# A token stage rewritten: VectorE's second operand in PSUM, V spread by DMA, groups written out

## The chip, the cores and the metric

The kernel runs on one core of a Trainium2 chip. The metric is the device time of one launch in microseconds, as the median of several runs. The engines are TensorE (PE in the profile; its weight loads are PEld), VectorE (DVE), ScalarE (ACT), GpSimd (POOL) and SyncE (SP, which here only issues DMAs).

## The reference

One layer of a tower: a token mixer, then a state-space mixer with residual and layer norm, then a gated feed-forward part with residual and layer norm. The change touches the token mixer alone:

```
A  = -exp(inv_A_real) + 1j*A_imag          # (256, 64): 256 tokens h, 64 states n
dtA = A * exp(log_dt)[:, None]
Ct = B * C / (1 - dtA/2) * dt              # C is the input x, (8, 256, 64) complex
dA = (1 + dtA/2) / (1 - dtA/2)
V  = exp(log(dA)[:, :, None] * l)          # l = 0..511, that is dA to the power l
K  = 2 * einsum('chn,hnl->chl', Ct, V).real   # (8, 256, 512), what the next stage reads
```

## The kernel before

The program runs in blocks one after another: `phase_token` (the formula above), `phase_decays`, the mixer, the feed-forward part. All engines meet between two blocks, so the first block's end moves everything behind it. The token block is the first 190 us of 2170.

**How the work is tiled.** A power l (0 to 511) is split as l = b + 32 q with 32 low powers b and 16 high ones q. `V` holds dA^b, `Q` holds the coefficient times dA^(32 q); both are complex, with real and imaginary part as separate planes, states and the two halves of the tokens on the partitions. The 256 tokens are handled as 16 groups of 16 (`GR`), each group in two halves of 8 (`HG`).

**Head of the block (lines 189 to 354).** SP loads the parameters, then `w_bc`, then x. VectorE works out the coefficients in a chain of 128-wide instructions, each waiting for the one before, then `pw`, dA to the powers 2^0 to 2^8, one squaring after the other (four instructions each, lines 342 to 346). Then two engines grow their tables by doubling with the helper `grow` (lines 251 to 257: four products, a subtraction, an addition): VectorE grows `V` in five levels (128, 256, 512, 1024, 2048 elements wide), GpSimd grows `Q` in five levels (128, 256 and three times 512). In both, every product and sum reads two operands in SBUF. GpSimd first makes `w2lo` (line 265), which only the next block needs.

**The groups (lines 203 to 428).** For group n:

- ScalarE copies the group's part of `Q` into `Qs` so that both halves of the partitions hold it (`spread_q`, line 210, two instructions) and its part of `V` into `Vs` with the signs of a complex product (`spread_v`, line 218, four instructions);
- the products T = x times `Qs` are four instructions 128x1024 a group: three on VectorE (line 363), one on GpSimd (line 286). That GpSimd makes a quarter of the products is so before and after;
- TensorE multiplies `Vs` with T into `tok_ps` (`sums`, line 404, 64 matmuls a group in two halves of 32), ScalarE copies that to `Y` (line 239), TensorE transposes it into `tok_pt` (line 421, four instructions), VectorE transposes blocks of it into `X2` (line 378), ScalarE rounds it to `hhi` (line 234), GpSimd subtracts to get `hlo` (line 297).

Buffers of T, `Vs`, `Qs`, `Y`, `X2` and the PSUM tiles are there twice, one for even and one for odd groups. Each engine has its order written out by hand in a `step`: VectorE makes the first half's two products of group n+2, transposes group n-1, makes the second half's product of group n+2; TensorE sums group n+1, then transposes group n; ScalarE spreads Q of group n+2, rounds group n-2, copies Y of group n, spreads V of group n+2; GpSimd subtracts group n-2, then makes its product of group n+2. `pairs` runs these steps as a loop over pairs of groups, with the first and last written out. Semaphores between the engines count instructions.

Of the kernel before, what the change touches and what calls it, by code (L numbers as in the profile page):

```python
# [91 lines left out]
def phase_token(nc, d, g):  # L92

    with ExitStack() as ctx:
# [9 lines left out]
        PAIRS = HH // GR  # L106
        QSTEPS = 6 * 5
        POW = 9
        x = sb("x", [P, H, NB])
        par = sb("tok_par", [P, 5, HH])  # L110
        w = sb("tok_w", [P, 8, HH])
        pw = sb("tok_pow", [P, POW, 2, HH])
        V = sb("V", [P, 2, HH, LB])
        Q = sb("Q", [P, 2, HH, A_LO, A_HI])
        tq = sb("tok_tq", [P, 2, HH * A_LO])
        Vs = sb("Vs", [P, 2, 2, GR, LB])
        Qs = sb("Qs", [P, 2, 2, GR, A_LO * A_HI])
# [9 lines left out]
        s_inx = sem("tok_inx")  # L127
        s_ident = sem("tok_ident")
# [20 lines left out]
        def group(i, k):  # L149

            return i * 2 + k

        def tokens(i, k):

            return i * GR + (GR * (k // 2) + HH * (k % 2))

        def there(i, k):
            return not isinstance(i, int) or 0 <= group(i, k) < 2 * PAIRS

        def pairs(eng, step):  # L160

            step(0, 0)
            step(0, 1)
            with eng.Fori(1, PAIRS - 1) as i:
                step(i, 0)
                step(i, 1)
            step(PAIRS - 1, 0)
            step(PAIRS - 1, 1)
            step(PAIRS, 0)
            step(PAIRS, 1)  # L170

        def of_group(t, i, k):

            return t.rearrange("p k (c h) -> p k c h", c=NB)[:, :, :, bass.ds(tokens(i, k), GR)]

        def of_half_tokens(i, k):

            return bass.ds(i * GR + GR * (k // 2), GR)

        def of_half(i, k, half):  # L180

            return (bass.ds(tokens(i, k) + HG * half, HG), [P, HG, A_LO * A_HI, NB],
                    lambda r: Qs[:, k % 2, r, HG * half:HG * half + HG, :].unsqueeze(3))

        @block.sync
        def _(sp):
            for half in range(2):
                rows = slice(64 * half, 64 * half + 64)
                sp.dma_start(par[rows, 0, :], d["log_dt"][HH * half:HH * half + HH].partition_broadcast(64)).then_inc(s_in, 16)
            sp.dma_start(par[:, 1:5, :], d["tokpar"]).then_inc(s_in, 16)  # L190
            sp.dma_start(g.stage[:], d["w_bc"]).then_inc(s_bcw, 16)
            sp.dma_start(x[:], d["x"]).then_inc(s_inx, 16)
            sp.dma_start(g.ident[:], d["ident"]).then_inc(s_ident, 16)

        @block.scalar
        def _(act):
            act.wait_ge(s_in, 48)
            nc.scalar.activation(W(0), par[:, 0, :], ACT.Exp).then_inc(s_exp, 1)
            nc.scalar.activation(W(1), par[:, 1, :], ACT.Exp).then_inc(s_exp, 1)
            act.wait_ge(s_bcw, 16)  # L200
            nc.scalar.activation(g.w2hi[:], g.stage[:], ACT.Copy).then_inc(s_bchi, 1)

            def spread_q(i, k):

                n, slot = group(i, k), k % 2
                wait(act, s_T, n * 3 - 3)
                wait(act, s_Tp, n - 1)
                for rows in (slice(0, 64), slice(64, 128)):
                    q = Q[64 * slot:64 * slot + 64, :, of_half_tokens(i, k)]
                    nc.scalar.activation(Qs[rows, slot], q.rearrange("p r h a b -> p r h (a b)"), ACT.Copy).then_inc(s_qs, 1)  # L210

            def spread_v(i, k):

                n, slot = group(i, k), k % 2
                wait(act, s_mm, n * 2 - 2)
                for rows, part, src, sign in ((slice(0, 64), 0, 0, 1.0), (slice(64, 128), 0, 1, -1.0),
                                              (slice(0, 64), 1, 1, -1.0), (slice(64, 128), 1, 0, -1.0)):
                    nc.scalar.activation(Vs[rows, slot, part], V[64 * slot:64 * slot + 64, src, of_half_tokens(i, k), :],
                                         ACT.Copy, scale=sign).then_inc(s_vs, 1)

            act.wait_ge(s_v, 1)
            act.wait_ge(s_q, QSTEPS)
            for k in range(2):
                spread_q(0, k)
            for k in range(2):
                spread_v(0, k)

            def step(i, k):
                n = group(i, k)
                if there(i, k + 2):  # L230
                    spread_q(i, k + 2)
                if there(i, k - 2):
                    act.wait_ge(s_x2, n - 1)
                    nc.scalar.activation(of_group(g.hhi[:], i, k - 2), X2[:, k % 2].rearrange("p h k c -> p k c h"),
                                         ACT.Copy).then_inc(s_hi, 1)
                if there(i, k):
                    act.wait_ge(s_mm, n * 2 + 2)
                    wait(act, s_tr, n - 1)
                    nc.scalar.activation(Y[:, k % 2], ps[k % 2][:], ACT.Copy).then_inc(s_y, 1)
                if there(i, k + 2):  # L240
                    spread_v(i, k + 2)

            pairs(act, step)

        def grow(tt, s, start, t, re, im, out_re, out_im, m, wait_for):

            dims = [int(v) for v in re.shape[1:]]
            size = dims[0] * (dims[1] if len(dims) > 1 else 1)
            t0, t1 = [t[:, i, 0:size].rearrange("p (h b) -> p h b", h=dims[0]) for i in range(2)]
            r, i = [pw[:, m, q, :].unsqueeze(2).to_broadcast([P] + dims) for q in range(2)]  # L250
            tt(out_re, re, r, ALU.mult).then_inc(s, 1)
            tt(t0, im, i, ALU.mult).then_inc(s, 1)
            tt(out_im, im, r, ALU.mult).then_inc(s, 1)
            tt(t1, re, i, ALU.mult).then_inc(s, 1)
            wait_for(start + 4)
            tt(out_re, out_re, t0, ALU.subtract).then_inc(s, 1)
            tt(out_im, out_im, t1, ALU.add).then_inc(s, 1)
            wait_for(start + 6)
            return start + 6

        @block.gpsimd
        def _(pool):
            tt = nc.gpsimd.tensor_tensor
            pool.wait_ge(s_bchi, 1)
            tt(g.w2lo[:], g.stage[:], g.w2hi[:].bitcast(F32), ALU.subtract).then_inc(s_bclo, 1)
            pool.wait_ge(s_pow, 1)
# [14 lines left out]
            def product(i, k):  # L281
                n = group(i, k)
                pool.wait_ge(s_qs, n * 2 + 2)
                wait(pool, s_mm, n * 2 - 2)
                h, src, q = of_half(i, k, 1)
                tt(T[:, 2 * (k % 2) + 1, 1], x[:, h, :].unsqueeze(2).to_broadcast(src), q(1).to_broadcast(src),
                   ALU.mult).then_inc(s_Tp, 1)

            pool.wait_ge(s_inx, 16)
            product(0, 0)  # L290
            product(0, 1)

            def step(i, k):
                if there(i, k - 2) and not (isinstance(i, int) and group(i, k) == 2 * PAIRS + 1):
                    n = group(i, k)
                    pool.wait_ge(s_hi, n - 1)
                    tt(of_group(g.hlo[:], i, k - 2), X2[:, k % 2].rearrange("p h k c -> p k c h"),
                       of_group(g.hhi[:].bitcast(F32), i, k - 2), ALU.subtract).then_inc(s_lo, 1)
                if there(i, k + 2):
                    product(i, k + 2)  # L300

            pairs(pool, step)

        @block.vector
        def _(dve):
# [9 lines left out]
            stt = nc.vector.scalar_tensor_tensor  # L315
            dve.wait_ge(s_exp, 2)
# [17 lines left out]
            after(tt(Q[:, 1, :, 0, 0], W(1), W(0), ALU.mult))  # L334

# [1136 lines left out]
```

## Time and profile before

| | us |
|---|---|
| median of 3 runs | 2172.44 |
| lowest and highest | 2171.55, 2173.84 |
| the profiled execution's own time | 2171.62 |
| its span (first to last instruction) | 2169.9 |

The profiled execution is 0.82 us faster than the median, and lies 1.72 us above its own span. Over the span TensorE is busy 89%, VectorE 71%, ScalarE 32%, GpSimd 30%, with a mean granted TensorE clock of 0.965 of full speed. In the profile a row of the timeline gives the start in us from the span's start, the duration, engine, line, operation and tiles. Where instructions of one engine overlap (the end of one and the start of the next), the distance between two starts is what an instruction costs in a row of them.

### The profile page before, as it was taken

The numbers are of one execution on the slowest core, as the hardware profiler recorded it, in microseconds if no ns is written. First come the engines' busy times: TensorE is split into PE (matmuls) and PEld (weight loads), VectorE is DVE, ScalarE is ACT, GpSimd is POOL, SyncE is SP. The second block draws the span as 40 slices with busy tenths as digits, with TensorE's granted clock in tenths as the row PEclk, the third lists the DMA queues.
The fourth block names the chain that finished last, engine by engine and source line by source line (L and its number), as shares of the span: only waits on it lengthen the run. The fifth ranks groups of instructions, "written<-read, shape, count | busy, mean of one in ns | idle before, by whom it ended". The sixth has DMA issues, their size and how long they took to land. (4 is left out here: it accounts for less than half of the span.)

```text
span 2169.9 us, 36809 instructions
## 1 busy us (share of the span) xinstructions
PE 1923.6 (89%) x12980; PEld 1519.9 (70%) x12980; DVE 1532.2 (71%) x2192; ACT 695.2 (32%) x1138; POOL 641.4 (30%) x394
## 2 busy tenths in 40 slices
PE   0367799999999999999999999999859999999995
PEld 0245677777777777777777777777658888888884
DVE  8995788788788788788788788788663333333335
ACT  0474533233233233233233233233142221111212
POOL 6774133233233233233233233233330000000000
PEclk9967999999999999999999999999969999999997
DMA  1000211111111111111111111111000000000002
GB/s 39 1 0 12 70 58 49 34 54 50 35 50 54 35 50 54 35 48 56 35 47 57 35 45 58 34 45 40 15 20 29 30 29 20 19 19 29 29 0 78
DMA packets 46764, 81.09 MB, mean 37 GB/s; under 512 B 14720, under 2 KB 15616, under 8 KB 46592
## 3 DMA queue, kind: packets, MB, share of 16 engines
q1 hardware_dynamic: 46720, 80.51, 11.9%
q8 instruction: 27, 0.44, 0.1%
q14 instruction: 17, 0.14, 0.0%
HBM read 74.72 MB, written 5.77 MB: 37 GB/s over the span
## 5 line engine op out<-in xcount | busy, mean ns | idle before, releaser
L910 POOL TENSOR_TENSOR M<-Z,G 128x512 f32<-128x512 f32 x128 | 164.7, 1287 | 865.1 <-DVE Z L845 865.1
L864 DVE SCALAR_TENSOR_TENSOR cv<-ph,par_j,cv 128x506 f32<-128x506 f32 (+2 forms) x384 | 285.1, 742 | 14.0 <-ACT cv L805 4.9
L889 DVE TENSOR_TENSOR acc<-acc,po 128x512 f32<-128x512 f32 x256 | 171.6, 686 | 121.9 <-PE po L973 121.9
L818 ACT ACTIVATE hs<-cv 128x512 f32<-128x512 f32 x128 | 81.0, 633 | 442.5 <-DVE cv L864 442.5
L434 PE MATMUL pg<-hhi,whi 128*128 128x512 f32 x512 | 211.8, 414 | 0.0
L434 PE MATMUL ph<-hhi,whi 128*128 128x512 f32 x512 | 207.8, 406 | 3.7 <-DVE wlo L829 3.7
L1259 DVE TENSOR_TENSOR f_y<-f_sg,f_pu 128x512 f32<-128x512 f32 x64 | 44.0, 688 | 233.9 <-PE f_pu L434 233.9
L805 ACT ACTIVATE cv<-ph,par_j 128x512 f32<-128x512 f32 x128 | 98.7, 771 | 328.9 <-PE ph L434 328.8
L973 PE MATMUL po<-w2hi,ye 128*128 128x512 f32 x512 | 174.2, 421 | 31.0 <-DVE acc L889 29.5
L434 PE MATMUL ph<-hhi,wlo 128*128 128x512 f32 x512 | 201.3, 393 | 0.0
L434 PE MATMUL ph<-hlo,whi 128*128 128x512 f32 x512 | 200.9, 392 | 0.0
L434 PE MATMUL pg<-hhi,wlo 128*128 128x512 f32 x512 | 200.4, 391 | 0.0
L434 PE MATMUL pg<-hlo,whi 128*128 128x512 f32 x512 | 199.4, 389 | 0.0
L916 POOL TENSOR_TENSOR sqa<-sqa,sq 128x512 f32<-128x512 f32 x128 | 195.0, 1523 | 2.1 <-ACT sq L798 2.1
L845 DVE TENSOR_TENSOR_SCAN Z<-dec,one 128x512 f32<-128x512 f32 x128 | 156.8, 1225 | 16.9
L1274 POOL TENSOR_TENSOR flo<-stage,fhi 128x1024 fp32r<-128x1024 f32 x15 | 36.1, 2404 | 427.8 <-ACT fhi L1217 427.8
L973 PE MATMUL po<-w2hi,yo 128*128 128x512 f32 x512 | 161.6, 397 | 0.0
L404 PE MATMUL tok_ps<-T,Vs 128*32 128x128 f32 x1024 | 52.8, 375 | 118.5 <-DVE T L363 117.8
L1266 DVE TENSOR_TENSOR acc<-acc,f_po 128x512 f32<-128x512 f32 x128 | 88.1, 688 | 86.2 <-PE f_po L1313 86.2
L973 PEld LDWEIGHTS po<-w2hi,ye 128*128 128x128 f32 x512 | 86.6, 188 | 74.5 <-DVE acc L889 56.4
L849 DVE TENSOR_TENSOR Hdt<-trY,dtz_j 128x512 f32<-128x512 f32 x128 | 86.9, 679 | 67.3 <-PE trY L942 67.3
L404 PEld LDWEIGHTS tok_ps<-T,Vs 128*32 128x32 f32 x1024 | 39.7, 150 | 129.7 <-issue 103.6
(217 smaller groups left out, 4344.7 us busy)
## 6 DMA issues: line engine op xcount, KB each, us to landing
dec<-decay SPq DMA_DIRECT2D x256, 128.0 KB, 2.9
stage<-in_w_mix SPq DMA_DIRECT2D x32, 516.0 KB, 4.1
wost<-in_w_out SPq DMA_DIRECT2D x16, 512.0 KB, 4.8
stage<-in_w_ffn SPq DMA_DIRECT2D x16, 512.0 KB, 3.5
f_wost<-in_w_down SPq DMA_DIRECT2D x8, 512.0 KB, 3.6
out<-acc SPq DMA_DIRECT2D x4, 1024.0 KB, 4.3
x<-in_x SPq DMA_DIRECT2D x1, 1024.0 KB, 6.2
dtz<-packed SPq DMA_DIRECT2D x1, 1024.0 KB, 5.2
```

The costliest lines, as they stand in the source:

```text
L404: mm = nc.tensor.matmul(ps[slot][32 * q:32 * q + 32, at // 4, :], Vs[:, slot, r, at, :], T[:, 2 * slot + half, r, m].rearrange("p a c -> p ...
L434: mm = nc.tensor.matmul(out, w_of(w, k), h_of(h, k), start=(k == 0 and n == 0), stop=(k == KE - 1 and n == 2))
L805: nc.scalar.activation(flat(cv[:]), ph[k % 2][:], ACT.Identity, bias=par[:, k // NT, 4:5], scale=par[:, k // NT, 3:4]).then_inc(s["cv0"], 1)
L818: nc.scalar.activation(hs[:, k % 2, :], flat(cv[:]), ACT.Silu).then_inc(s["hs"], 1)
L845: nc.vector.tensor_tensor_scan(Z[:].rearrange("p h c l -> p (h c l)"), dec[:, v % 2, :], one[:].rearrange("p n l -> p (n l)"), 0.0, ALU.mu ...
L849: tt(Hdt[:, v % 2], tr.rearrange("p (c h d) -> p c h d", c=CP, h=2), dtz[:, jv % 2, 0, v % NT, :].rearrange("p (h c) -> p c h", h=2).unsqu ...
L864: stt(cv[:, :, late:], projected[:, :, 0:H - late], par[:, k // NT, tap:tap + 1], cv[:, :, late:], ALU.mult, ALU.add).then_inc(s["conv"], 1)
L889: tt(g.acc[:, n, :], g.acc[:, n, :], po[n % 2][:], ALU.add).then_inc(s["acc"], 1)
L910: tt(M[:], Z[:], g.G[:, CP * (v % NT):CP * (v % NT) + CP, :].unsqueeze(1).to_broadcast([P, 2, CP, CHUNK]), ALU.mult).then_inc(s["M"], 1)
L916: tt(g.sqa[:, u % NT, :], g.sqa[:, u % NT, :], sq[:], ALU.add).then_inc(s["sqa"], 1)
L973: mm = nc.tensor.matmul(po[n % 2][:], y_of(kk, a)[:, cols], b[:, tile, :], start=(tile == 0 and a == 0 and b is wohi), stop=(tile == 1 and ...
L1266: tt(g.acc[:, n, :], g.acc[:, n, :], po[n % 4][:], ALU.add).then_inc(s["acc"], 1)
```

## The change

`phase_token` is written anew; nothing else of the program changes.

- **Operands in PSUM.** ScalarE writes the group's Q into `qp`, two PSUM tiles, and VectorE's products read it there, x staying in SBUF. A second, smaller copy `Qp` in SBUF (the quarter that GpSimd needs) takes two more ScalarE instructions of 64x128. For the growth of `V`, ScalarE copies the powers to PSUM (`pwp`), and VectorE's temporary `tv` lies in PSUM as well, one buffer now instead of two, which adds a wait to each level. GpSimd grows `Q` as before, in SBUF.
- **Signs.** GpSimd negates the lower half of x once, and ScalarE makes a third plane of Q, the negated imaginary part, in three instructions as Q's levels come ready. The signs in the V spread go.
- **V by DMA.** `spread_v` leaves ScalarE: SP issues four DMAs of 128 KB a group, from `V` to `Vs` in SBUF, which has three slots now.
- **Order.** x is loaded ahead of `w_bc`; `w2lo` is made behind GpSimd's first two products. The powers take three instructions a squaring instead of four, and two memsets of `V` move to the block's start.
- **No loop.** The steps are written out for all 16 groups; their order on each engine stays, without ScalarE's `spread_v`.

```diff
-        Q = sb("Q", [P, 2, HH, A_LO, A_HI])
+        Q = sb("Q", [P, 3, HH, A_LO, A_HI])
-        Vs = sb("Vs", [P, 2, 2, GR, LB])
-        Qs = sb("Qs", [P, 2, 2, GR, A_LO * A_HI])
+        Vs = sb("Vs", [P, VSLOTS, 2, GR, LB])
+        Qp = sb("Qp", [P, 2, HG, A_LO * A_HI])
...
+            pwp = early.enter_context(nc.psum_tensor("tok_pwp", [P, VPOW + 1, 2, HH], F32))
+            tv = early.enter_context(nc.psum_tensor("tok_tv", [P, HH * LB // 2], F32))
+        qp = [ctx.enter_context(nc.psum_tensor(f"tok_qp{i}", [P, 2, GR, A_LO * A_HI], F32)) for i in range(2)]
...
+            sp.wait_ge(s_v, 1)
+            for n in range(GROUPS):
+                slot = n % VSLOTS
+                wait(sp, s_mm, 2 * (n - VSLOTS) + 2)
+                for rows, part, src in ((slice(0, 64), 0, 0), (slice(64, 128), 0, 1),
+                                        (slice(0, 64), 1, 1), (slice(64, 128), 1, 0)):
+                    sp.dma_start(Vs[rows, slot, part], V[64 * (n % 2):64 * (n % 2) + 64, src, half_tokens(n), :]).then_inc(s_vs[slot], 16)
...
+            for m in range(VPOW):
+                act.wait_ge(s_pw, m + 1)
+                nc.scalar.activation(pwp[:, m], pw[:, m], ACT.Copy).then_inc(s_pwp, 1)
...
-                    nc.scalar.activation(Qs[rows, slot], q.rearrange("p r h a b -> p r h (a b)"), ACT.Copy).then_inc(s_qs, 1)
+                for rows, last in ((slice(0, 64), 2), (slice(64, 128), 1)):
+                    nc.scalar.activation(qp[slot][rows], q[:, 0:last + 1:last, half_tokens(n), :], ACT.Copy).then_inc(s_qs, 1)
+                for rows, last in ((slice(0, 64), 2), (slice(64, 128), 1)):
+                    nc.scalar.activation(Qp[rows, slot], q[:, last, at + HG:at + GR, :], ACT.Copy).then_inc(s_qs, 1)
...
+            for part, (lo, hi) in enumerate(((0, 2), (2, 3), (3, 4))):
+                act.wait_ge(s_q, QSTEPS - 12 + 6 * part)
+                nc.scalar.activation(Q[:, 2, :, :, lo:hi], Q[:, 1, :, :, lo:hi], ACT.Copy, scale=-1.0).then_inc(s_qneg, 1)
...
+            nc.gpsimd.tensor_scalar(x[64:128], x[64:128], -1.0, None, ALU.mult).then_inc(s_negx, 1)
...
+                tt(w[:, 4:6, :], pw[:, m - 1], pw[:, m - 1], ALU.mult).then_inc(s_dv, 1)
+                stt(pw[:, m, 1, :], re, 2.0, im, ALU.mult, ALU.mult).then_inc(s_dv, 1)
...
+                tt(out_re, re, r, ALU.mult).then_inc(s_dv, 1)
+                tt(t, im, i, ALU.mult).then_inc(s_dv, 1)
+                tt(out_im, im, r, ALU.mult).then_inc(s_dv, 1)
+                chain[0] += 3
+                dve.wait_ge(s_dv, chain[0])
+                after(tt(out_re, out_re, t, ALU.subtract))
+                after(tt(t, re, i, ALU.mult))
+                after(tt(out_im, out_im, t, ALU.add))
...
+                    q = qp[n % 2][:, r, HG * half:HG * half + HG, :].unsqueeze(3).to_broadcast([P, HG, A_LO * A_HI, NB])
+                    tt(T[:, slot, r], x_of(n, half), q, ALU.mult).then_inc(s_T, 1)
```

## Rows read from the trace of the kernel before

**Rows 1.** Windows growth, groups, tail: PE, PEld, DVE, ACT, POOL busy; PEclk, DMA, GB/s.
```profile
24.10:78.20 54.10, 0.00 (x0) 0.00 (x0) 53.70 (x31) 0.00 (x0) 51.20 (x30) 1.00 0.00 0
78.20:182.60 104.40, 64.18 (x1048) 47.87 (x1048) 102.97 (x63) 80.66 (x124) 72.72 (x28) 0.72 0.00 1
182.60:190.20 7.60, 3.84 (x40) 2.88 (x40) 3.48 (x5) 4.28 (x6) 4.57 (x3) 0.50 0.00 0
```

**Rows 2.** Timeline of VectorE and GpSimd, narrow windows in one pair of groups.
```profile
153.60 0.70 DVE L378 STREAM_TRANSPOSE X<-tok_pt 128x512 f32<-128x512 f32 x1
155.34 1.21 DVE L363 TENSOR_TENSOR T<-x,Qs 128x1024 f32<-128x1024 f32 x1
156.47 2.55 DVE L363 TENSOR_TENSOR T<-x,Qs 128x1024 f32<-128x1024 f32 x1
155.73 2.21 POOL L297 TENSOR_TENSOR hlo<-X,hhi 128x512 f32 x1 [3.14 <-ACT hhi L234]
157.90 2.93 POOL L286 TENSOR_TENSOR T<-x,Qs 128x1024 f32<-128x1024 f32 x1
167.21 0.70 DVE L378 STREAM_TRANSPOSE X<-tok_pt 128x512 f32<-128x512 f32 x1
```

**Rows 3.** Mixer stage: all of line 849 (ns min/median/max), then timeline at 281.6.
```profile
L849 DVE TENSOR_TENSOR Hdt<-trY,dtz_j x128: 665/668/692, 259.6 to 1544.6; 128x512 f32<-128x512 f32 x128
281.65 0.67 DVE L849 TENSOR_TENSOR Hdt<-trY,dtz_j 128x512 f32<-128x512 f32 x1
282.23 1.42 DVE L856 TENSOR_TENSOR ye<-y,ye 128x512 fp32r<-128x512 f32 x1
281.81 1.29 POOL L910 TENSOR_TENSOR M<-Z,G 128x512 f32<-128x512 f32 x1 [4.84 <-DVE Z L845]
```

**Rows 4.** Timeline of the last level of growth, VectorE and GpSimd.
```profile
61.05 3.40 DVE L252 TENSOR_TENSOR T<-V,tok_pow 128x2048 f32<-128x2048 f32 x1
58.94 3.36 POOL L252 TENSOR_TENSOR tok_tq<-Q,tok_pow 128x512 f32<-128x512 f32 x1
62.26 3.37 POOL L253 TENSOR_TENSOR Q<-Q,tok_pow 128x512 f32<-128x512 f32 x1
```

**Rows 5.** Timeline of one squaring of the powers on VectorE, start to next start.
```profile
15.17 0.29 DVE L342 TENSOR_TENSOR tok_w<-tok_pow 128x128 f32<-128x128 f32 x1
15.38 0.28 DVE L343 TENSOR_TENSOR tok_w<-tok_pow 128x128 f32<-128x128 f32 x1
16.22 0.29 DVE L342 TENSOR_TENSOR tok_w<-tok_pow 128x128 f32<-128x128 f32 x1
```

**Rows 6.** Timeline at 8 us: GpSimd's w2lo beside a 128-wide VectorE instruction.
```profile
8.03 2.88 POOL L265 TENSOR_TENSOR w2lo<-stage,w2hi 128x1280 fp32r<-128x1280 f32 x1 [7.58 <-ACT w2hi L201]
8.53 2.53 DVE L326 SCALAR_TENSOR_TENSOR tok_w<-tok_w 128x128 f32<-128x128 f32 x1
```

**Rows 7.** Groups of instructions by line: count, busy us, mean ns.
```profile
L218 ACT ACTIVATE Vs<-V 64x512 f32 x48 | 30.1, 628 | 1.0
L234 ACT ACTIVATE hhi<-X 128x512 f32 x12 | 13.2, 1100 | 15.2 <-DVE X L378 15.0
L297 POOL TENSOR_TENSOR hlo<-X,hhi 128x512 fp32r<-128x512 f32 x3 | 4.6, 1523 | 4.7 <-ACT hhi L234 4.7
```

**Rows 8.** Timeline of TensorE: half a group's sums twice, then a group's transposes.
```profile
104.67 1.08 PE L404 MATMUL tok_ps<-T,Vs 128*32 128x128 f32 x32 [1.85 <-DVE T L363]
107.64 1.94 PE L404 MATMUL tok_ps<-T,Vs 128*32 128x128 f32 x32 [1.89 <-DVE T L363]
109.51 1.12 PE L421 MATMUL tok_pt<-ident,Y 128*128 128x128 f32 x4
```

**Rows 9.** Window at the low clock, columns as in the first group.
```profile
107.50:117.00 9.50, 7.05 (x102) 5.35 (x103) 9.50 (x7) 6.66 (x11) 6.36 (x3) 0.50 0.00 0
```

**Rows 10.** DMA: size and us to landing; then one issue on SP's queue.
```profile
dec<-decay SPq DMA_DIRECT2D x256, 128.0 KB, 2.9
3.56 0.43 SPq L193 DMA_DIRECT2D ident<-in_ident  x1
```

More of the change, by code:

```diff
@@ L147, in phase_token, with tokens, of_group, half_tokens @@
         block = ctx.enter_context(nc.Block())
[L149 to L183, printed above, removed]
+        def tokens(n):
+            return GR * (n // 2) + HH * (n % 2)
+        def of_group(t, n):
+            return t.rearrange("p k (c h) -> p k c h", c=NB)[:, :, :, tokens(n):tokens(n) + GR]
+        def half_tokens(n):
+            return slice(GR * (n // 2), GR * (n // 2) + GR)
+        def there(n):
+            return 0 <= n < GROUPS
+        def x_of(n, half):
+            at = tokens(n) + HG * half
+            return x[:, at:at + HG, :].unsqueeze(2).to_broadcast([P, HG, A_LO * A_HI, NB])
         @block.sync
@@ L221, in _ @@
-            act.wait_ge(s_v, 1)
[L222 to L232, printed above, removed]
+                q = Q[64 * slot:64 * slot + 64].rearrange("p r h a b -> p r h (a b)")
+                at = tokens(n) - HH * slot
@@ L235, in step @@
                                          ACT.Copy).then_inc(s_hi, 1)
-                if there(i, k):
+                if there(n):
                     act.wait_ge(s_mm, n * 2 + 2)
                     wait(act, s_tr, n - 1)
[L239 to L259, printed above, removed]
@@ L279, in _, with product @@
             assert at == QSTEPS
-            def product(i, k):
-                n = group(i, k)
-                pool.wait_ge(s_qs, n * 2 + 2)
+            def product(n):
+                pool.wait_ge(s_qs, n * 4 + 4)
                 wait(pool, s_mm, n * 2 - 2)
[L285 to L295, printed above, removed]
-                    pool.wait_ge(s_hi, n - 1)
[L297 to L302, printed above, removed]
+                tt(T[:, 2 * (n % 2) + 1, 1], x_of(n, 1),
+                   Qp[:, n % 2].unsqueeze(3).to_broadcast([P, HG, A_LO * A_HI, NB]), ALU.mult).then_inc(s_Tp, 1)
+            product(0)
+            product(1)
+            pool.wait_ge(s_bchi, 1)
+            tt(g.w2lo[:], g.stage[:], g.w2hi[:].bitcast(F32), ALU.subtract).then_inc(s_bclo, 1)
+            for n in range(GROUPS + 1):
+                if there(n - 2):
+                    pool.wait_ge(s_hi, n - 1)
+                    tt(of_group(g.hlo[:], n - 2), X2[:, n % 2].rearrange("p h k c -> p k c h"),
+                       of_group(g.hhi[:].bitcast(F32), n - 2), ALU.subtract).then_inc(s_lo, 1)
+                if there(n + 2):
+                    product(n + 2)
         @block.vector
@@ L315, in _ @@
             stt = nc.vector.scalar_tensor_tensor
+            nc.vector.memset(V[:, 0, :, 0], 1.0).then_inc(s_dv, 1)
+            nc.vector.memset(V[:, 1, :, 0], 0.0).then_inc(s_dv, 1)
+            chain[0] += 2
             dve.wait_ge(s_exp, 2)
@@ L365, in _ @@
-            dve.wait_ge(s_inx, 16)
-            for k in range(2):
+                    q = qp[n % 2][:, r, HG * half:HG * half + HG, :].unsqueeze(3).to_broadcast([P, HG, A_LO * A_HI, NB])
+                    tt(T[:, slot, r], x_of(n, half), q, ALU.mult).then_inc(s_T, 1)
+            dve.wait_ge(s_negx, 1)
+            for n in range(2):
                 for half in range(2):
-                    products(0, k, half)
-            def step(i, k):
-                if there(i, k + 2):
-                    products(i, k + 2, 0)
-                if there(i, k - 1):
-                    n = group(i, k)
+                    products(n, half)
@@ L375, in step @@
+            for n in range(GROUPS + 1):
+                if there(n + 2):
+                    products(n + 2, 0)
+                if there(n - 1):
                     dve.wait_ge(s_tr, n)
@@ L409, in _ @@
             pe.wait_ge(s_ident, 16)
-            sums(0, 0)
-            def step(i, k):
-                if there(i, k + 1):
-                    sums(i, k + 1)
-                if there(i, k):
-                    n = group(i, k)
-                    pe.wait_ge(s_y, n + 1)
-                    wait(pe, s_x2, n - 1)
-                    for m in range(4):
-                        mm = nc.tensor.transpose(pt[k % 2][:, 4 * m:4 * m + 4, :].rearrange("p h b -> p (h b)"),
-                                                 Y[:, k % 2, m, :], g.ident[:])
-                    mm.then_inc(s_tr, 1)
-            pairs(pe, step)
+            sums(0)
+            for n in range(GROUPS):
+                if there(n + 1):
+                    sums(n + 1)
+                pe.wait_ge(s_y, n + 1)
+                wait(pe, s_x2, n - 1)
+                for m in range(4):
+                    mm = nc.tensor.transpose(pt[n % 2][:, 4 * m:4 * m + 4, :].rearrange("p h b -> p (h b)"),
+                                             Y[:, n % 2, m, :], g.ident[:])
+                mm.then_inc(s_tr, 1)
 def split_matmuls(nc, out, whi, wlo, g, w_of, h_of):
```

122 lines of the change are left out of this document (70 added, 52 removed).

## Prediction

> **What bounds the kernel now.** The table of stretches comes first, because the token block ends at a meeting of all engines: what it loses or gains moves all that follows. The reader is to see that VectorE is the only engine without idle time: 53.70 us busy of 54.10 while the tables grow, 102.97 of 104.40 while the groups run [rows 1]. TensorE is busy for 64.18 of those 104.40, ScalarE for 80.66, GpSimd for 72.72.
>
> Second comes the timeline of single instructions. Two transposes of the same place in the order start 13.61 us apart (167.21 - 153.60), so a pair of groups costs 13.61 us, a group 6.8. In it a product takes 1.21 us once, with the next one starting after 1.13, and 2.55 us the next time [rows 2]. The second began at 156.47, while GpSimd's subtraction ran from 155.73 to 157.94, and ended 1.08 us after it. GpSimd's product was issued at 157.90, and ended at 160.83, 1.81 us after VectorE's (159.02). Each stood still while the other ran: 1.1 us is VectorE's own time, 1.8 GpSimd's. In the growth the same is seen with other sizes: GpSimd's instructions start 3.32 us apart, the time of one of each engine [rows 4].
>
> Third, is it the second operand in SBUF that does it? In the mixer stage line 849 has one operand in PSUM. It started at 281.65, GpSimd's two-operand product at 281.81; they took 0.67 and 1.29 us, and over all 128 of the line the longest is 692 ns. The instruction behind it, with both operands in SBUF, needs 1.42 us for the same 512 elements [rows 3]. So a VectorE instruction with one operand in PSUM runs beside GpSimd without loss. This carries the forecast.
>
> **The change part by part.**
>
> *Prices.* Spacing of VectorE's instructions with nothing to wait for: 0.21 us at 128 elements [rows 5], 1.13 at 1024 [rows 2], so 0.08 + 1.03 per 1000 elements: 0.34, 0.61 and 2.18 us at 256, 512 and 2048. A wait for the instruction before adds 0.11: a squaring takes 1.05 us in four instructions, two of which go at 0.21 and two at (1.05 - 0.42)/2 = 0.32 [rows 5]. No row has these shapes with an operand in PSUM, or a VectorE result in PSUM. From below, line 849 is no slower than an equal instruction in SBUF would be (512 elements by the spacing 0.61, its duration 0.67). From above I allow 0.1 us more for each. For the growth I take none, as row 849 is the nearest.
>
> The Trainium skill ("VectorE: DVE Perf Modes", section "The TRN2 errata") gives a PSUM source 120 fixed cycles where an SBUF source has 58, so 62 cycles at 0.96 GHz, 65 ns an instruction. By it the 30 instructions of growth and the 48 products would cost 5 us more, and the time would be about 2116. Line 849's 668 ns for 512 elements show no such addition; no row here compares the two at 1024.
>
> *Head.* Eight squarings lose an instruction each: 0.34 + 0.32 + 0.32 = 0.98 instead of 1.05, 0.6 us in all. Two memsets leave the chain at 0.21 each, 0.4 us; they run while VectorE still waits for its parameters. Together -1.0. GpSimd's negation of x falls into the same chain as `w2lo` did, which held one VectorE instruction for 2.53 us instead of 0.29 [rows 6]. No row shows a one-operand GpSimd instruction of 2048 elements; between no hold (-2.2) and twice that hold (+2.2) I take 0. ScalarE's five copies of powers follow the squarings one by one, with ScalarE idle; the last is due four squarings before the growth starts.
>
> *Growth of V.* Each of five levels has six instructions, four of them waited for. Sum of spacings: 6 x (0.21 + 0.34 + 0.61 + 1.13 + 2.18) = 26.8, plus 20 x 0.11 = 2.2: 29.0 us, where it is 54.1 now [rows 1]. That is -25.1, if GpSimd no longer holds VectorE, and with 0.1 more for each instruction -22.1. GpSimd is freed as well: an instruction of 512 elements costs it 3.32 - 2.18 = 1.14 us [rows 4]. 18 of them are 20.5, the two small levels some 6 (an estimate, scaled from 1.14 by size with a fixed part), so Q is ready about 27 us after the start, against 29 for V. Behind it comes ScalarE's last negation, at most the 1.10 us of a strided copy of 512 [rows 7]. It hides by about 1 us. At the 1.29 us of an undisturbed product [rows 3] Q would be late by 3.
>
> *Groups.* VectorE makes six products for groups 0 and 1, then 14 steps of three products and one transpose. A step of its own work is 3 x 1.13 + 0.70 = 4.1 us; with 0.05 for each PSUM operand, half of the allowance, 4.25. So 6.8 + 14 x 4.25 = 66.3 us from the first product (79.7 now, 1.5 behind the end of growth; the wait for two ScalarE copies stays) to the last (182.6): 102.9 now, -36.6.
>
> That VectorE bounds the step needs every other engine under 4.25. ScalarE: two copies into PSUM (0.63 each in SBUF [rows 7]; into PSUM unseen, 0.5 to 0.8), two of 64x128 (0.3 each, an estimate from 0.63 for 512), the rounding at 1.10, Y at 0.6: 3.6 us. It was 5.5 with the four V copies of 0.63, which hid behind VectorE. GpSimd: product 1.81, subtraction 1.52 undisturbed [rows 2, 7], 3.3 us. `w2lo`, some 2.7 us, now stands behind its first two products, ahead of its third, which waits for the sums of group 0 in any case. TensorE: 2 x 1.08 + some 0.6 = 2.8 us at 2.4 GHz, 2 x 1.94 + 1.12 = 5.0 at 1.2 GHz [rows 8]. Its work for a group is due 3 us ahead of VectorE's use (a product and the next group's transpose lie between), so a few slow groups are absorbed. At the start TensorE has done nothing for 50 us, and the first slow groups I count as 1.5 us of waiting.
>
> *V by DMA.* SP issues four a group at 0.43 us; 128 KB land in 2.9 us [rows 10], so a group's V is there about 4.7 us after its issue starts. The slot comes free with the sums of group n-3, some 9 us before it is needed. SP has nothing else queued, and no other engine waits on it. For the first group it takes 4.7 us after V is grown; TensorE began 5.7 behind it before, so nothing is lost. The loop's going I count as nothing, since its register work lies on sequencers whose engines are busy. The tail of 7.6 us [rows 1] stays: the same chain through five engines.
>
> *Sum.* -1.0 - 25.1 - 36.6 + 1.5 = -61.2. From the profiled 2171.62 that is 2110.4; the median shown lies 0.82 above it, so the forecast is **2111 us**.
>
> **The rivals.**
>
> *TensorE at its low clock bounds the step.* The stretch from 107.5 to 117.0 had 0.50 granted, that is 1.2 GHz, with TensorE busy 74% of it [rows 9]; over the groups the mean was 0.72 [rows 1], so 44% of the time was at 2.4. Held at 1.2 GHz, a step takes 5.0: 6.8 + 70.0 = 76.8, 10.5 more than forecast, some 2121. Against it: at 5.0 us TensorE would have no idle time, and it had some in that stretch. Chance 0.13.
>
> *GpSimd bounds.* If its product costs twice the 1.29 of 512 elements [rows 3], it needs 2.6 + 1.5 = 4.1 a step plus the wait for the rounding ahead of it, some 4.5; and Q late by 3. That gives 2111 + 3.5 + 3 = 2117. For it: its span of 1.81 is worked out by subtraction. Chance 0.08.
>
> *VectorE is still held.* If x alone in SBUF is enough to collide, growth and groups stay, and only the head changes: 2171. Against it: 128 of 128 at line 849. Chance 0.04.
>
> *The other side: V's DMAs run one after another.* Four of 2.9 us, each begun when the last has landed, are 11.6 us a group, and TensorE waits: 6.8 + 14 x 11.6 = 169 where it is 102.9, some +66 - 26 = +40, or 2213. It is slower than before from a step of (102.9 + 26 - 6.8)/14 = 8.7 us, so from 2.2 us for each DMA. For it: no row shows a DMA from SBUF to SBUF. Against it: an issue of 0.43 doesn't wait for the landing. Chance 0.04.
>
> **How the numbers follow.** Forecast 0.68 (2104 to 2117 alone: step 4.1 to 4.5, hold of the negation either way), TensorE 0.13, GpSimd 0.08, VectorE still held 0.04, DMAs 0.04, the rest, a smaller gain from several at once, 0.03. About 0.2%, 4.3 us, is what a measurement tells from no change. Faster: 0.68 + 0.13 + 0.08 + 0.03 = 0.92; same 0.04; slower 0.04. The range reaches from 2103 (step 4.1, no hold) to 2126: the low clock's 2121, with Q late and the PSUM allowance on top.
>
> **What would show it.** Right: growth ends near 52 us; products of line 363's kind take 1.2 us each whatever GpSimd does, GpSimd's about 1.8 to 2.0; a pair of groups takes 8.2 to 8.6 us, with VectorE busy over 95%; the block ends near 129. Wrong: products above 2 us beside GpSimd (the operand in PSUM frees nothing), VectorE idle for TensorE with PEclk at 0.5 (the clock), TensorE idle for `Vs` (the DMAs), VectorE's first product late by Q. A time above 2126 would mean that one of these took half the gain.

## The result, and the profile after

The changed kernel takes **2110.64 us** (median of 4 runs, 2110.14 to 2111.07) where the one before took 2173.02 beside it: a ratio of 0.9712, 95% interval 0.9698 to 0.9727. The forecast was 2111. The profiled execution took 2111.01 us, with a span of 2108.9.

The table of stretches of the changed kernel: start and end, length, then busy us of PE, PEld, DVE, ACT, POOL, then PEclk, DMA share and GB/s.

```profile
23.80:53.70 29.90, 0.00 (x0) 0.00 (x0) 29.18 (x31) 2.32 (x2) 29.17 (x28) 1.00 0.00 0
53.70:59.30 5.60, 0.00 (x0) 0.00 (x0) 0.04 (x1) 2.36 (x4) 3.00 (x3) 1.00 0.70 162
59.30:120.40 61.10, 42.97 (x1036) 33.85 (x1040) 61.07 (x61) 46.87 (x88) 51.62 (x29) 1.00 0.54 125
120.40:127.50 7.10, 2.92 (x64) 1.98 (x52) 3.79 (x5) 5.34 (x6) 5.28 (x4) 1.00 0.00 0
```

Beside [rows 1] the reader sees the growth of V at 29.90 us where it was 54.10, a gap of 5.60 in which VectorE does nothing (1.5 before), and groups in which VectorE is busy 61.07 of 61.10 us, with a granted TensorE clock of 1.00, that is 2.4 GHz (mean 0.72 before).

The timeline of VectorE, from the last instruction of growth over the first products to one step of the groups (a row with x3 is three instructions in a row); then GpSimd's, from the first of its three large levels on.

```profile
51.33 2.29 DVE L349 TENSOR_TENSOR V<-V,tok_tv 128x2048 f32<-128x2048 f32 x1
59.33 12.53 DVE L359 TENSOR_TENSOR T<-x,tok_qp 128x1024 f32<-128x1024 f32 x11 [5.59 <-ACT tok_qp L210]
75.78 0.70 DVE L372 STREAM_TRANSPOSE X<-tok_pt 128x512 f32<-128x512 f32 x1
76.41 3.44 DVE L359 TENSOR_TENSOR T<-x,tok_qp 128x1024 f32<-128x1024 f32 x3
79.77 0.70 DVE L372 STREAM_TRANSPOSE X<-tok_pt 128x512 f32<-128x512 f32 x1
```
```profile
31.89 1.32 POOL L251 TENSOR_TENSOR Q<-Q,tok_pow 128x512 f32<-128x512 f32 x1
51.12 1.32 POOL L253 TENSOR_TENSOR Q<-Q,tok_pow 128x512 f32<-128x512 f32 x1
52.40 1.32 POOL L254 TENSOR_TENSOR T<-Q,tok_pow 128x512 f32<-128x512 f32 x1
53.80 1.52 POOL L256 TENSOR_TENSOR Q<-Q,T 128x512 f32<-128x512 f32 x1
55.27 1.52 POOL L257 TENSOR_TENSOR Q<-Q,T 128x512 f32<-128x512 f32 x1
75.23 1.95 POOL L271 TENSOR_TENSOR T<-x,Qp 128x1024 f32<-128x1024 f32 x1
77.71 1.56 POOL L281 TENSOR_TENSOR hlo<-X,hhi 128x512 fp32r<-128x512 f32 x1 [0.52 <-ACT hhi L226]
```

A step is now 3.99 us (79.77 - 75.78), a pair of groups 7.98 where it was 13.61 [rows 2]. The three products from 76.41 on take 3.44 us although GpSimd's product (1.95) ends beside the first of them and its subtraction (1.56) runs beside the others; before, GpSimd's two took 2.93 and 2.21. Over the whole stage one line of each (count: ns min/median/max, first and last start) tells the same; the last row is V's DMAs, which landed 2.2/2.3/3.3 us (min/median/max) after their issue:

```profile
L359 DVE TENSOR_TENSOR T<-x,tok_qp x48: 1182/1207/1220, 59.3 to 120.3; 128x1024 f32<-128x1024 f32 x48
L271 POOL TENSOR_TENSOR T<-x,Qp x16: 1944/1957/1993, 59.9 to 119.2; 128x1024 f32<-128x1024 f32 x16
L189 SPq DMA_DIRECT2D Vs<-V x64: 461/597/1369, 53.8 to 112.7; - x64
```

### The profile page after: what moved, and what is told of

The parts are those of the page before. It is cut to its first block and busy times, and to the rows that moved or that the text cites. A ratio compares the mean times of both kernels' runs of the same rounds, so it can differ in the third digit from the quotient of the medians.

```text
span 2108.9 us, 36569 instructions
## 1 busy us (share of the span) xinstructions
PE 1902.3 (90%) x12980; PEld 1505.6 (71%) x12980; DVE 1469.0 (70%) x2185; ACT 668.8 (32%) x1114; POOL 604.7 (29%) x395
## 5 line engine op out<-in xcount | busy, mean ns | idle before, releaser
L959 PE MATMUL po<-w2hi,ye 128*128 128x512 f32 x512 | 174.6, 422 | 30.7 <-DVE acc L875 29.3
L941 PEld LDWEIGHTS trY<-M,Hdt 64*64 64x64 f32 x4096 | 73.4, 134 | 69.2 <-issue 69.2
L420 PEld LDWEIGHTS ph<-hhi,whi 128*128 128x128 f32 x512 | 96.3, 188 | 27.0 <-issue 3.8
```

The lines of the kernel that those rows point to most:

```text
L420: mm = nc.tensor.matmul(out, w_of(w, k), h_of(h, k), start=(k == 0 and n == 0), stop=(k == KE - 1 and n == 2))
L941: mm = nc.tensor.matmul(trY[64 * h:64 * h + 64, q, CHUNK * c:CHUNK * c + CHUNK], Hdt[rows, v % 2, c, h, :], M[rows, h, c, :], start=True, ...
L959: mm = nc.tensor.matmul(po[n % 2][:], y_of(kk, a)[:, cols], b[:, tile, :], start=(tile == 0 and a == 0 and b is wohi), stop=(tile == 1 and ...
```

## The experiments

The theory: VectorE with both operands in SBUF and GpSimd take turns, each standing still while the other's instruction runs (a hold); an operand in PSUM ends that, in the growth and in the products separately, and only then is GpSimd's quarter of the products worth anything. Each part is undone alone. All ratios are to the kernel before, run on the same chip. Runs 1 to 4 are from one chip, runs 5 and 6 and the first times of 7 and 8 from a second, run 9 and the second times of 7 and 8 from a third. On the second chip the kernel before took 2171.01 us, 2 us less than the 2173.02 above, so a difference of 2 us between a time there and 2110.64 says nothing by itself.

**1. Products with the operand in SBUF.**

```diff
-        qp = [ctx.enter_context(nc.psum_tensor(f"tok_qp{i}", [P, 2, GR, A_LO * A_HI], F32)) for i in range(2)]
+        qp = [sb(f"tok_qp{i}", [P, 2, GR, A_LO * A_HI]) for i in range(2)]
```


> The changed kernel with one edit: the tiles qp lie in SBUF instead of PSUM, so VectorE's products read two SBUF operands again; growth, DMAs and order stay as changed. Theory (hold: a VectorE instruction with two SBUF operands and a GpSimd instruction that reads SBUF exclude each other for their whole duration): a group's step goes from 3.99 us back to about 3.99 plus GpSimd's 1.8 and 1.4, so 6.5 to 7.0; 14 steps give +35 to +42, 2146 to 2153 us; single products beside GpSimd 2.3 to 3.0 us. Rival (what was worth it is ScalarE's relief from V and the loop's going, and the operand's place does not matter): products 1.2 us, step 4.0, 2111 us.

Measured 2155.23 us (2152.65 to 2157.23), ratio 0.9918 [0.9901, 0.9935]: 44.6 us of the gain are gone, more than the 35 to 42 expected. VectorE's timeline up to the first transpose and in one pair of groups, and GpSimd's in that pair:

```profile
59.21 22.31 DVE L359 TENSOR_TENSOR T<-x,tok_qp 128x1024 f32<-128x1024 f32 x11 [5.70 <-ACT tok_qp L210]
95.04 0.70 DVE L372 STREAM_TRANSPOSE X<-tok_pt 128x512 f32<-128x512 f32 x1
95.67 4.79 DVE L359 TENSOR_TENSOR T<-x,tok_qp 128x1024 f32<-128x1024 f32 x3
101.01 7.70 DVE L359 TENSOR_TENSOR T<-x,tok_qp 128x1024 f32<-128x1024 f32 x3
108.63 0.70 DVE L372 STREAM_TRANSPOSE X<-tok_pt 128x512 f32<-128x512 f32 x1
```
```profile
102.29 2.45 POOL L281 TENSOR_TENSOR hlo<-X,hhi 128x512 fp32r<-128x512 f32 x1
104.69 2.93 POOL L271 TENSOR_TENSOR T<-x,Qp 128x1024 f32<-128x1024 f32 x1
```

A pair takes 13.59 us (108.63 - 95.04), the 13.61 of before to 0.02, although V comes by DMA and the loop is written out here. GpSimd's product takes the 2.93 of before, its subtraction 2.45 where the row of before shows 2.21. So the gain of the groups is lost when that one operand moves, and nothing else has. The expectation counted 14 steps alone, which is 14 x 2.8 = 39; the eleven products ahead of the first transpose, six of them for groups 0 and 1, took 22.31 us too, against 12.53 in the changed kernel.

**2. Growth with the operands in SBUF.**

```diff
-                r, i = [pwp[:, m, k, :].unsqueeze(2).to_broadcast([P, HH, b]) for k in range(2)]
+                r, i = [pw[:, m, k, :].unsqueeze(2).to_broadcast([P, HH, b]) for k in range(2)]
```
(and the temporary `tv` as a part of T, in SBUF)

> The changed kernel with one edit: in the growth of V the powers are read from pw and the temporary tv lies in SBUF, so every growth instruction of VectorE has two SBUF operands; the groups stay as changed. Theory (hold): growth of V and Q go in lockstep again, some 53 us instead of 30 (V) and 33 (Q); the first product comes at about 79 to 80 instead of 59.3, so +20 to +21, 2131 us; the groups' step stays 3.99. Rival (growth is bound by the chain of waits and not by the hold): +0 to +3, 2111 to 2114 us.

Measured 2131.55 us (2131.17 to 2132.22), ratio 0.9809 [0.9792, 0.9825]: 20.9 us of the gain are gone, as the theory has it. The engines go in step again, one instruction of each every 3.3 us, as in [rows 4], and V is ready at 76.34 instead of 53.68. VectorE, then GpSimd:

```profile
62.70 3.40 DVE L344 TENSOR_TENSOR V<-V,tok_pow 128x2048 f32<-128x2048 f32 x1
76.34 0.06 DVE L350 MEMSET tok_w<- 128x1 f32 x1
```
```profile
63.91 3.37 POOL L253 TENSOR_TENSOR Q<-Q,tok_pow 128x512 f32<-128x512 f32 x1
```

**3. V spread by ScalarE.**

```diff
...
-                    sp.dma_start(Vs[rows, slot, part], V[64 * (n % 2):64 * (n % 2) + 64, src, half_tokens(n), :]).then_inc(s_vs[slot], 16)
+                    nc.scalar.activation(Vs[rows, slot, part], V[64 * (n % 2):64 * (n % 2) + 64, src, half_tokens(n), :],
+                                         ACT.Copy).then_inc(s_vs[slot], 1)
...
```


> The changed kernel with one edit: V is spread by four ScalarE instructions a group again (64x512, no sign needed) and not by SP's DMAs. Theory (with VectorE freed, ScalarE's queue would be the bound: two copies to PSUM 1.2, two small ones 0.6, rounding 1.0, Y 0.6, V 2.6 make 6.0 us a step): the step goes from 3.99 to 5.9 to 6.1, 14 steps give +27 to +30, 2138 to 2141 us, with VectorE waiting for ScalarE. Rival (V's copies stay hidden, as they were before the change): step 4.0, 2110 to 2112 us.

Measured 2141.3 us (2139.27 to 2143.87), ratio 0.9851 [0.9834, 0.9867]: 30.7 us. The step is 6.0 to 6.1 us, and the waits from 65 to 155 us, behind the first group (total us, times, longest), name ScalarE's work:

```profile
DVE T L365 <- ACT tok_qp L203: 26.1, 14, 2.1
PE tok_ps L402 <- ACT Vs L213: 23.2, 14, 2.0
```

With a step of 6.8 us the DMAs bring nothing: run 1 has them and takes 13.59 us a pair, the kernel before has ScalarE's copies and takes 13.61. With the step at 4 us they are what keeps ScalarE from setting it.

**4. The loop of before, written out.**

```diff
-            with eng.Fori(1, PAIRS - 1) as i:
+            for i in range(1, PAIRS - 1):
```


> The kernel before with one edit: the loop over pairs of groups in the token stage is written out, nothing else. Theory (the loop cost nothing, since its register work lies behind busy engines): 2172 to 2174 us, no difference. Rival (the loop's register instructions on VectorE's sequencer, 24 of 0.07 us, and its branches lay on the path): 2 to 4 us faster, 2169 to 2171. The other way (fetching the longer code delays an engine): slower by some us, with idle time of an engine put down to issue.

Measured 2173.04 us (2170.58 to 2175.55), ratio 1.0003 [0.9993, 1.0013]: nothing.

**5. Before, without GpSimd's quarter** (VectorE makes all four products of a group).

```diff
...
-                if there(i, k + 2):
-                    product(i, k + 2)
...
-                for r in range(2 - half):
+                for r in range(2):
...
```


> The kernel before with GpSimd's share of the products taken away: VectorE makes all four of a group. In the profile of before a group takes 6.8 us, of which two of VectorE's products are held to 2.3 to 2.4 us each beside GpSimd's two operations and one runs free at 1.2. If GpSimd and VectorE take turns at SBUF when both have two operands there, GpSimd's quarter brought before nothing: a step of four free products (4 x 1.2), the transpose (0.63) and about 1.3 of hold by GpSimd's subtraction is 6.6 to 6.8, 14 of them 0 to 3 us less than before: 2170 to 2173 us, hlo's subtraction being the only GpSimd work left. If GpSimd's product ran beside VectorE's before and the long products have another cause, one more product a group costs 14 x 1.2 = 17 us: 2190.

Measured 2165.51 us (2164.97 to 2166.62), ratio 0.9974 [0.9964, 0.9984]. It is 5.5 us faster than with GpSimd's help, more than the theory's 0 to 3. VectorE's timeline, and GpSimd's:

```profile
95.54 0.70 DVE L370 STREAM_TRANSPOSE X<-tok_pt 128x512 f32<-128x512 f32 x1
96.18 5.92 DVE L355 TENSOR_TENSOR T<-x,Qs 128x1024 f32<-128x1024 f32 x4
102.02 0.70 DVE L370 STREAM_TRANSPOSE X<-tok_pt 128x512 f32<-128x512 f32 x1
```
```profile
97.70 2.17 POOL L292 TENSOR_TENSOR hlo<-X,hhi 128x512 f32 x1 [21.74 <-ACT hhi L233]
```

A step is 6.48 us: four products at 1.13, the transpose's 0.63, and 1.33 of hold by the subtraction. Before, the step of 6.80 was three products, the same 0.63, and two holds. If the subtraction held as long there, GpSimd's product held VectorE for 6.80 - 3.39 - 0.63 - 1.33 = 1.45 us, to save it 1.13.

**6. After, without GpSimd's quarter** (the same edit; ScalarE's `Qp` copies go too).

```diff
...
-                if there(n + 2):
-                    product(n + 2)
...
-                for r in range(2 - half):
+                for r in range(2):
...
```


> The changed kernel with GpSimd's share of the products taken away: VectorE makes all four of a group out of PSUM, and ScalarE's two copies for GpSimd's operand go. If GpSimd now really works beside VectorE (VectorE's second operand being in PSUM), a step is 3.99 + 1.21 = 5.2 us, 14 x 1.21 = 17 us more: 2127 to 2129 us. If GpSimd's quarter still brought nothing, because what was won came from the operand's place alone, the time stays at 2110 to 2112.

Measured 2127.9 us (2127.57 to 2129.64), ratio 0.9805 [0.979, 0.982]. That is 17.3 us above the changed kernel's 2110.64; counted from each one's own time of the kernel before (43.1 us below it, against 62.4) it is 19.3. VectorE's timeline shows a step of 5.13 (90.30 - 85.17), one free product more:

```profile
85.17 0.70 DVE L365 STREAM_TRANSPOSE X<-tok_pt 128x512 f32<-128x512 f32 x1
90.30 0.69 DVE L365 STREAM_TRANSPOSE X<-tok_pt 128x512 f32<-128x512 f32 x1
```

The same quarter cost 5.5 us with the operand in SBUF and is worth 17 to 19 with it in PSUM.

**7. After, x negated by ScalarE.**

```diff
+            nc.scalar.activation(x[64:128], x[64:128], ACT.Copy, scale=-1.0).then_inc(s_negx, 1)
...
-            nc.gpsimd.tensor_scalar(x[64:128], x[64:128], -1.0, None, ALU.mult).then_inc(s_negx, 1)
```


> The changed kernel with the negation of half of x made by ScalarE instead of GpSimd. In the trace after, GpSimd's negation runs 5.4 us from 8.0 us on and an instruction of VectorE's in the computation of the poles takes 3.5 us beside it, where its like takes 0.1 to 0.2. If that is a hold, VectorE's powers, and with them both tables, come 3.2 to 3.4 us earlier, and the end with them: 2107 to 2107.6 us. If the powers are not on the path that sets the end (ScalarE's copies of the powers, delayed by its new work, or a transfer), the time stays within 1 us of 2110.6.

> ScalarE's negation of x once more: 2106.3 to 2107.5 us. If the clock behind the stage is an accident of the execution, the second trace may show the stages behind the token stage at other lengths than the first (first: 2.2 us more between the token stage's end and the mixer than the changed kernel, 1.8 less at the start of the feed-forward part); if it belongs to the kernel, the same lengths.

Measured 2106.87 us (2106.34 to 2108.33), ratio 0.9706 [0.9693, 0.9719], and again 2108.26 (2107.33 to 2108.28), 0.9702 [0.9689, 0.9715]. In that second comparison the changed kernel ran on the same chip: 2110.20 (2109.72 to 2111.71), with no overlap. It beats both kernels. That the first median lies just below the 2107 to 2107.6 expected is luck, for on that chip the kernel before was 2 us faster too. GpSimd's negation and the VectorE instruction beside it in the changed kernel:

```profile
8.00 5.37 POOL L237 TENSOR_SCALAR x<-x 64x2048 f32<-64x2048 f32 x1 [7.55 <-DMA x<-in_x]
```
```profile
8.26 3.52 DVE L311 SCALAR_TENSOR_TENSOR tok_w<-tok_w 128x128 f32<-128x128 f32 x1
```

and with ScalarE:

```profile
8.47 0.29 DVE L311 SCALAR_TENSOR_TENSOR tok_w<-tok_w 128x128 f32<-128x128 f32 x1
7.59 1.91 ACT L197 ACTIVATE x<-x 64x2048 f32<-64x2048 f32 x1 [2.03 <-DMA x<-in_x]
56.30 8.00 DVE L359 TENSOR_TENSOR T<-x,tok_qp 128x1024 f32<-128x1024 f32 x7 [5.58 <-ACT tok_qp L212]
```

The first product comes 3.0 us earlier (59.33 to 56.30), and the wait for Q stays at 5.6. Of that 1.9 us arrive at the end by the medians of the second comparison, less than the 3.2 to 3.4 expected. Its two traces lie further apart, by 2.9 us at the mixer's first matmul (186.3 and 183.4) and by 3.0 at the last of the feed-forward part (2068.1 and 2065.1).

**8. The same, and the last level of Q shared with VectorE** (behind V, VectorE makes the real part's product with an operand in PSUM, and the subtraction).

```diff
...
-            for hi in range(2):
-                at = more(q(slice(0, 4), hi), q(slice(0, 4), 2 + hi), 8)
+            at = more(q(slice(0, 4), 0), q(slice(0, 4), 2), 8)
...
+            after(tt(q_re, Q[:, 0, :, :, 1], pwp[:, VPOW, 0, :].unsqueeze(2).to_broadcast([P, HH, A_LO]), ALU.mult))
+            dve.wait_ge(s_q, QSTEPS)
+            tt(q_re, q_re, tq[:, 0].rearrange("p (h b) -> p h b", h=HH), ALU.subtract).then_inc(s_qd, 1)
...
```


> As the run with ScalarE's negation, and of GpSimd's last growth of Q the product out of the real part with the power's real part, and the subtraction behind it, are made by VectorE behind V (the power's real and imaginary part copied to PSUM for it); GpSimd makes the imaginary part first, so that ScalarE's last negation of it runs beside the rest. In the trace after, Q is ready 4.2 us behind V (57.9 against 53.7), and VectorE is idle for 5.6 us. Taking two of GpSimd's 30 operations (1.35 + 1.52 us) and the negation (1.1) off Q's end leaves it at 54, 0.3 behind V; VectorE adds about 2 x 0.6 us of its own behind both: Q ready at 55.2 instead of 57.9 counted from the same start. Expected 2.5 to 3 us below the run with ScalarE's negation alone: 2104 to 2105 us. If the wait at 53.7 is not for Q (the first of V's transfers, or ScalarE's copies of Q), it stays at that run's time.

> The run with the last level of Q shared once more. Its first trace ended the groups 2.0 us before that with ScalarE's negation alone, and lost 1.6 where the feed-forward part begins (granted clock 0.78 against 0.94). If this loss is an accident, the median of further rounds lies below the other's, at 2105 to 2106 us; if it belongs to the kernel, both stay level at 2107.

Measured 2107.26 us (2106.25 to 2108.9), ratio 0.9707 [0.9694, 0.972], and again 2107.28 (2105.05 to 2108.78), 0.9696 [0.9683, 0.971]. The stage does what was expected, less 0.5: the first product comes at 54.30, 2.0 earlier.

```profile
54.30 10.27 DVE L377 TENSOR_TENSOR T<-x,tok_qp 128x1024 f32<-128x1024 f32 x9 [1.44 <-ACT tok_qp L215]
```

But against run 7 the medians are 0.4 more and 1.0 less, where 2.5 to 3 less were expected. That the 2 us reach the end is not shown. The two traces of this one program tell why so little can be told: TensorE's first instructions of the decays, the mixer and the feed-forward part (first and last start), in the first trace and in the second.

```profile
L438 PE MATMUL pd<-hhi,w2hi x16: 389/398/659, 123.5 to 136.5; 128*64 128x512 f32 x16
L438 PE MATMUL ph<-hhi,whi x512: 389/389/629, 182.4 to 1465.5; 128*128 128x512 f32 x171
L438 PE MATMUL f_pg<-hhi,fhi x256: 388/389/763, 1553.3 to 2064.2; 128*128 128x512 f32 x128
```
```profile
L438 PE MATMUL pd<-hhi,w2hi x16: 387/392/657, 123.5 to 135.5; 128*64 128x512 f32 x16
L438 PE MATMUL ph<-hhi,whi x512: 389/389/767, 183.2 to 1467.6; 128*128 128x512 f32 x171
L438 PE MATMUL f_pg<-hhi,fhi x256: 389/389/767, 1554.9 to 2065.6; 128*128 128x512 f32 x128
```

Both leave the token stage at 123.5. They are 0.8 us apart at the mixer, 2.1 at its last `ph`, 1.4 at the end, with the same instructions. The granted clock differs on the way: from 123.5 to 150.0 us it was 0.89 in the first and 0.94 in the second, from 150.0 to 182.4 it was 0.89 and 0.83. The two ran on two chips, but one chip alone gives as much: its launches of this program spread over 2.7 us in the first comparison and 3.7 in the second.

**9. The changed kernel once more.**

> The changed kernel once more, for a second trace. In the first, 63.0 us were won by the mixer's first matmul and 61.0 at the end; 1.7 of the 2 went where the feed-forward part begins, in whose first 10 us the granted clock was 0.80 against 0.93 before. If that is an accident of one execution, a second trace may show 0.93 there, an offset that stays at 62.6, and the executions of one kernel differ by up to 2 us with no instruction moved. If it belongs to the kernel (the stage's new length puts the boundary where the clock is late), it comes again with 0.80 and 61. The median: 2110 to 2111 us.

Measured 2110.2 us (2109.72 to 2111.71), ratio 0.9713 [0.97, 0.9726]. For the 2 us given back behind the stage, the same rows of before (where the stage ends at 190.2 [rows 1]), then of after:

```profile
L434 PE MATMUL ph<-hhi,whi x512: 389/389/628, 249.0 to 1531.6; 128*128 128x512 f32 x171
L434 PE MATMUL f_pg<-hhi,fhi x256: 389/389/764, 1619.2 to 2128.8; 128*128 128x512 f32 x128
```
```profile
L420 PE MATMUL pd<-hhi,w2hi x16: 387/392/628, 128.2 to 140.2; 128*64 128x512 f32 x16
L420 PE MATMUL ph<-hhi,whi x512: 389/389/632, 186.1 to 1469.0; 128*128 128x512 f32 x171
L420 PE MATMUL f_pg<-hhi,fhi x256: 389/389/765, 1557.4 to 2067.9; 128*128 128x512 f32 x128
```

The lead is 62.0 at the stage's end, 62.9 at the mixer, 61.8 at the start of the feed-forward part and 60.9 at its end. The first 10 us of that part had these grants, columns as in the table of stretches, before and after:

```profile
1619.20:1629.20 10.00, 9.97 (x37) 8.15 (x38) 1.38 (x2) 3.48 (x5) 0.36 (x1) 0.84 0.34 107
```
```profile
1557.40:1567.40 10.00, 9.98 (x34) 8.03 (x35) 1.15 (x2) 3.00 (x4) 0.00 (x0) 0.75 0.36 107
```

So 0.9 us less of full-speed TensorE there, as much as the last 0.9 lost; that the one is the other is argued and not shown. (The expectation's 0.80 and 0.93 are not what these two windows show.) The second trace of the changed kernel shows 0.75 again, which speaks for the kernel's timing rather than accident at that spot; in run 7 the same stretch had 0.85 in one trace and 0.75 in the other, which speaks for accident. Two traces each don't decide it. What sets the moment of the grant stays open.

## Why the prediction was right, and where its terms were not

The mechanism was the one forecast, and runs 1, 2, 5 and 6 show it directly. The Trainium skill ("SBUF — State Buffer", section "Who interferes with whom") states it too: a VectorE instruction with two SBUF inputs contends with a GpSimd instruction that reads SBUF, one with at most one SBUF input, outside what the page calls 2-port modes, doesn't. The traces agree: products of 1182 to 1220 ns over all 48 here, up to 3923 ns in run 1.

The time met within 0.4 us, but by terms that cancelled, so that this nearness is luck (us, from rows of both traces):

| step of the prediction | forecast | measured | from |
|---|---|---|---|
| head | -1.0 | -0.3 | start of growth 24.1 to 23.8 |
| growth of V | -25.1 | -24.2 | 54.1 to 29.9 |
| Q hides behind V | 0 | +4.1 | wait before the first product 1.5 to 5.6 |
| groups | -36.6 | -40.7 | 102.9 to 62.2 (59.33 to 121.5: last start 120.3, and 1.2) |
| TensorE's slow start | +1.5 | 0 | no wait of VectorE for TensorE |
| tail | 0 | -0.9 | 7.6 to 6.7 |
| later stages | 0 | +1.1 | 62.0 at 128.2, 60.9 at the end |
| sum | -61.2 | -60.9 | the spans: 2169.9 to 2108.9 |

**Head.** The negation of x was bounded by -2.2 and +2.2 and taken at 0. It took 5.37 us and held VectorE for 3.2 (3.52 instead of 0.29) where `w2lo` had held it for 2.2 [rows 6]: +1.0, which undoes the forecast -1.0; where the measured -0.3 comes from was not traced. Run 7 takes the hold away, and the growth starts 3.0 us earlier.

**Q late.** This step failed. "Q is ready about 27 us after the start" rested on 1.14 us for GpSimd's instruction, got by subtracting VectorE's 2.18 from the common pace of 3.32 [rows 4], and on an estimate of 6 for the two small levels. Undisturbed, a product takes 1.28 from start to start (52.40 - 51.12) and a sum 1.47 (55.27 - 53.80). The three large levels took 24.9 (31.89 to 56.79, which is 55.27 + 1.52) instead of 20.5, the small ones ahead of them 8.0. So Q was there 33.0 us after 23.8, and with ScalarE's 1.1 behind it 4.2 us after V. Subtracting was wrong because the two engines, taking turns, went faster than their own spacings add up to: 2.18 + 1.28 is 3.46, not 3.32. The 1.29 of an undisturbed product [rows 3] was the better price, but by the prediction's own terms it makes Q late by 1.3 (18 x 1.29 + 6 + 1.1 - 29.0), not by the "3" in the text; the sums' 1.47 and the small levels make up the rest.

**Groups.** The step was put at 4.25, VectorE's own 4.1 and half of an allowance for PSUM. It is 3.99: three products at 1.12 and a transpose that costs 0.63 in the row, not its duration of 0.70; the pair's 7.98 lies below the 8.2 to 8.6 that was to show the forecast right. The range's lower end of 2103 doesn't come out of its own terms either: a step of 4.1 and no hold take 2.1 and 2.2 off 2111, which leaves 2107. The allowance had no ground: the free product in SBUF took 1175 ns at the least (run 1), in PSUM 1182. The Trainium skill's addition of 62 cycles, 65 ns, for a PSUM source ("VectorE: DVE Perf Modes", section "The TRN2 errata") isn't seen at 1024 elements, and its 2116 us did not come. Nor is it seen at 128. VectorE's timeline, the first instruction of the growth's first level and the first of its second, then the first again as run 2 has it, with both operands in SBUF:

```profile
23.79 0.40 DVE L342 TENSOR_TENSOR V<-V,tok_pwp 128x128 f32<-128x128 f32 x1
26.09 0.42 DVE L342 TENSOR_TENSOR V<-V,tok_pwp 128x256 f32<-128x256 f32 x1
```
```profile
23.55 0.41 DVE L342 TENSOR_TENSOR V<-V,tok_pow 128x128 f32<-128x128 f32 x1
```

The level took 2.30 us where the prediction's spacings give 6 x 0.21 + 4 x 0.11 = 1.70: 0.6 of the 0.9 by which growth was over. Those spacings came from squarings of 0.29 us an instruction [rows 5]. The first instruction of growth takes 0.40 with an operand in PSUM and 0.41 with both in SBUF, so PSUM is not what makes it longer; GpSimd's first began 0.1 us behind it in both. What does was not tested: at its first level growth reads and writes every 32nd element of `V`, while the squarings go over elements side by side.

**TensorE.** The rival with the largest chance, the low clock at 2121, did not come: over the groups the grant was 1.00. The slow start did come. These are its first 128 matmuls, the sums of two groups:

```profile
61.83 6.40 PE L396 MATMUL tok_ps<-T,Vs 128*32 128x128 f32 x128 [61.83 <-DVE T L359]
```

From 72 us on, 32 of them take 1.08 us, so 128 would take 4.3. But no wait of VectorE for TensorE followed, so the 1.5 us had no place in the sum. (The granted clock reads 1.00 in these microseconds too, as it does in the kernel before from 80 to 90 us, where 32 took 1.93; at the start of the groups it doesn't tell the pace.) Nor did GpSimd bound: 1.96 + 1.57 = 3.5 of 3.99. ScalarE's 46.87 us of 61.10 are 3.06 a step, less than the 3.6 forecast. TensorE has no wait for V's DMAs in the groups. Runs 1 and 3 confirm that the DMAs were needed only at the new step, and run 4 that the loop cost nothing.

## What to carry to other kernels

Where VectorE and GpSimd work side by side on two-operand instructions, look first at where the operands lie: with both of VectorE's in SBUF, handing GpSimd a share can cost more than it saves (here some 1.45 us of hold for 1.13 saved), and one operand in PSUM turns the same share into a gain. Price an engine that will be freed from such turns by its undisturbed rows; subtracting one engine's time from the common pace came out too low here (1.14 for 1.28 and 1.47). Of a gain of 1 or 2 us in one stage, ask whether two executions of the same program differ by less.

## What was not expected of the hardware

GpSimd's negation of 64x2048 elements, with one operand, took 5.37 us, ScalarE's the same work 1.91, and GpSimd's one operand was enough to hold a VectorE instruction with two in SBUF for 3.2 us. One program, leaving the token stage at the same 123.5 us twice, was up to 2.1 us apart in later stages, with TensorE's granted clock at 0.89 in the one and 0.83 in the other from 150.0 to 182.4 us.
